# Pass three of a graph network: y in node order, edges tile by tile, two jobs moved from GpSimd to ScalarE

**Trace summary.** How to read it: one execution, slowest core, us unless ns; L and a number is a source line. 1 busy time by engine, 2 the same in 40 slices (tenths; PEclk the granted TensorE clock), 3 DMA queues, 4 the chain that set the end, 5 groups by cost and what they waited for, 6 DMA issues and landing times. The chain is left out here.

```text
span 1687.3 us, 44787 instructions
## 1 busy us (share of the span) xinstructions
PE 1539.3 (91%) x10714; PEld 1373.0 (81%) x10714; DVE 1277.8 (76%) x3977; ACT 1069.3 (63%) x2654; POOL 1162.4 (69%) x1600
## 2 busy tenths in 40 slices
PE   1699999999959999999469999999999999999996
PEld 1588888888738888888469999999999999999985
DVE  2699999999828888889436767777777777777765
ACT  0477777777727777777425666666666666666655
POOL 5588888888278888882287666666676666666421
PEclk9899999999969999999789999999999999999998
DMA  2599999999848999999554555555555555555431
GB/s 75 132 299 297 304 306 304 308 294 318 278 148 274 295 301 300 293 301 288 156 126 113 138 133 142 139 137 134 134 138 139 137 137 135 133 137 139 124 106 50
DMA packets 435212, 330.90 MB, mean 196 GB/s; under 512 B 147024, under 2 KB 350354, under 8 KB 435122
## 3 DMA queue, kind: packets, MB, share of 16 engines
q1 hardware_dynamic: 370658, 212.78, 44.2%
q10 hardware_dynamic: 45648, 78.54, 13.5%
q0 software_dynamic: 18816, 38.57, 9.1%
HBM read 188.25 MB, written 141.46 MB: 195 GB/s over the span
## 5 line engine op out<-in xcount | busy, mean ns | idle before, releaser
L981 POOL TENSOR_TENSOR node_in<-node_in,b2b_bc 128x512 f32<-128x512 f32 x98 | 128.6, 1312 | 220.2 <-PE banks L1012 220.1
L392 POOL DMA_INDIRECT erows<-x_tab,src_now x196 | 215.2, 1098 | 45.8 <-issue 35.1
L532 ACT ACTIVATE std<-mv,eps 128x4 f32<-128x4 f32 x196 | 58.1, 296 | 288.4 <-DVE mv L523 279.8
L392 POOL DMA_INDIRECT erows<-in_x_dram,src_now x196 | 206.0, 1051 | 48.6 <-issue 41.9
L392 POOL DMA_INDIRECT erows<-y_tab,src_now x196 | 202.2, 1032 | 46.5 <-issue 44.6
L356 ACT ACTIVATE part<-banks,omu_mean 128x128 f32<-128x128 f32 x392 | 122.6, 364 | 105.7 <-PE banks L326 82.0
L1151 DVE TENSOR_TENSOR aggT_lo<-banks,aggT_hi 128x512 fp32r<-128x512 f32 x98 | 67.8, 692 | 148.6 <-ACT aggT_hi L1096 148.6
L552 ACT ACTIVATE done<-val,nmr,rstd 128x128 f32<-128x128 f32 x392 | 161.1, 491 | 0.0
L1065 PE MATMUL banks<-w2b,node_hid 128*128 128x128 f32 x784 | 151.2, 274 | 1.0 <-DVE val L1147 1.0
L1066 PE MATMUL banks<-w2b,node_hid 128*128 128x128 f32 x784 | 151.6, 275 | 0.0
L368 DVE SCALAR_TENSOR_TENSOR mess_rows<-banks,u_mean,part 128x128 f32<-128x128 f32 x392 | 118.5, 344 | 41.7 <-ACT part L356 34.7
(11 more groups left out here) (192 smaller groups left out, 5084.8 us busy)
## 6 DMA issues: line engine op xcount, KB each, us to landing
window_rows<-messages SPq DMA_DIRECT2D x588, 64.0 KB
node_in<-in_x_dram SPq DMA_DIRECT2D x98, 256.0 KB
z_tab<-done SPq DMA_DIRECT2D x98, 256.0 KB
x_tab<-val ACTq DMA_DIRECT2D x98, 256.0 KB
node_in<-z_tab ACTq DMA_DIRECT2D x98, 256.0 KB
y_tab<-done ACTq DMA_DIRECT2D x98, 256.0 KB
node_in<-y_tab SPq DMA_DIRECT2D x98, 256.0 KB, 3.0
out_dram<-done SPq DMA_DIRECT2D x98, 256.0 KB, 2.3
```

Of the source, the lines that this page charges most:

```text
L392: pool.indirect_dma_start(erows[:, g.slot(8), v, :], None, table, IndirectOffsetOnAxis(ap=src_now[:, g.slot(8), v:v + 1], axis=0), bounds_ ...
L981: pool.tensor_tensor(node_in[:, n.slot(8), :, :], node_in[:, n.slot(8), :, :], b2b_bc[:, :].unsqueeze(1).to_broadcast([P, U, D]), ALU.add) ...
```

**Old kernel.**

| what | before |
|---|---|
| median of 3 runs | 1686.54 us |
| profiled execution | 1689.1 us, span 1687.3 us |
| TensorE busy over the span | 1539.3 us (91%) |
| VectorE, ScalarE, GpSimd busy | 1277.8, 1069.3, 1162.4 us |
| pass three, 840 to 1600 us: TensorE, VectorE, ScalarE, GpSimd | 743.25, 526.51, 458.58, 530.99 us |
| the same stretch: DMA share, rate | 0.51, 134 GB/s |
| pass two, 480 to 780 us: DMA share, rate | 0.92, 282 GB/s |

**Task.**

```python
x = _layernorm(x + _L0_gnn_ref(...))        # two convolutions: passes one and two, y
h = jnp.concatenate([x[row], edge_attr], axis=1)
h = jax.nn.relu(h @ W1a + b1a) @ W1b + b1b  # edges of pass three
s = jax.ops.segment_sum(h, col, num_segments=x.shape[0])
agg = s / jnp.maximum(cnt, 1.0)[:, None]
h2 = jnp.concatenate([x, agg, u[batch]], axis=1)
out = _layernorm(x + jax.nn.relu(h2 @ W2a + b2a) @ W2b + b2b)  # nodes of pass three
```

**Patch.** Pass two stores y in node order (512-byte rows, tile by tile) in place of four consecutive nodes for each partition, and pass three loads it so; the row numbers of y are then the node numbers. Edges of pass three are taken tile by tile (edge 128v + p), so the sources and inverse counts of pass three are transposed in that order, messages are stored tile by tile, and the attribute loads have one dimension less. GpSimd's two operations, the bias mean and the high part of the attributes, become one activation and a pair of activations on ScalarE, done one group ahead at the end of its step. The arithmetic that made the row numbers of y goes away.

```diff
-        y_tab = nc.dram_tensor("y_tab", (NODE_GROUPS * NODES, D), F32).ap()
+        y_tab = nc.dram_tensor("y_tab", (N, D), F32).ap()
...
+        def store_message_tiles(sp, g, out_rows, buffer, s_ms, s_part, s_put):
+
+            if g.real():
+                at = sp.snap(g.base()) if not g.static else g.base()
+                sp.wait_ge(s_ms, g.done(1))
+                if g.last():
...
+                else:
+                    sp.dma_start(out_rows[bass.ds(at, EDGES), :].rearrange("(v p) f -> p v f", p=P),
+                                 buffer[:, g.slot(4), :, :]).then_inc(s_put[g.slot(4)], 16)
...
                     if edges and g.static and g.number == 4:
                         weights_low(dve)
-                        rows_of_y(dve)
...
-                    store_nodes(act, n.back(4), y_tab, four_nodes, done, norm.s_y, s_put, placed=True)
+                    store_nodes(act, n.back(4), y_tab, tile_nodes, done, norm.s_y, s_put)
...
-                            sp.dma_start(attr_blocks[a * Q:(a + 1) * Q, g.slot(2), :].rearrange("j (v b i) -> j v b i", v=V, i=Q),
-                                         edge_attr[bass.ds(at, EDGES), a * Q:(a + 1) * Q].rearrange("(b j v) i -> j v b i", v=V, j=Q)
+                            sp.dma_start(attr_blocks[a * Q:(a + 1) * Q, g.slot(2), :].rearrange("j (b i) -> j b i", i=Q),
+                                         edge_attr[bass.ds(at, EDGES), a * Q:(a + 1) * Q].rearrange("(b j) i -> j b i", j=Q)
...
-                    store_messages(sp, g.back(4), messages[2], mess, s_ms, s_eput)
+                    store_message_tiles(sp, g.back(4), messages[2], mess, s_ms, s_part, s_eput)
...
-                    load_nodes(sp, n.back(-3), y_tab, four_nodes, s_x, s_T, placed=True)
+                    load_nodes(sp, n.back(-3), y_tab, tile_nodes, s_x, s_T)
...
-                        if g.follows(4):
-                            pool.wait_ge(s_ms, g.back(4).done(1))
                         if g.follows(2):
                             pool.wait_ge(s_eH, g.back(2).done(1))
-                        pool.wait_ge(s_aT, g.done(1))
-                        pool.tensor_tensor(b1b_mean[:, g.slot(4), :, :], b1b_bc[:, :].unsqueeze(1).to_broadcast([P, V, D]),
-                                           at_group(inv_all, g).unsqueeze(2).to_broadcast([P, V, D]), ALU.mult).then_inc(s_bm, 1)
-                        pool.tensor_copy(edgeT_hi[:, g.slot(2), 0:EDGES], rowsT[:, g.slot(2), :]).then_inc(s_ath, 1)
                         pool.wait_ge(s_ath, g.done(1))
...
+                def attr_high(act, g):
+
+                    if g.real():
+                        if g.follows(2):
+                            act.wait_ge(s_eH, g.back(2).done(1))
+                        act.wait_ge(s_aT, g.done(1))
+                        act.activation(edgeT_hi[:, g.slot(2), 0:EDGES], rowsT[:, g.slot(2), :], ACT.Copy).then_inc(s_ath, 1)
+                        if g.follows(4):
+                            act.wait_ge(s_ms, g.back(4).done(1))
+                        for v in range(V):
+                            a = act.activation(b1b_mean[:, g.slot(4), v, :], b1b_bc[:, :], ACT.Copy, scale=at_group(inv_all, g)[:, v:v + 1])
+                        a.then_inc(s_bm, 1)
+
+                if edges:
+                    attr_high(act, edge_group(0))
                 def step(g, n):
...
                             act.activation(node_hid[:, n1.slot(2), m, :], bank[5 + m][:, :], ACT.Relu, bias=c2_col[:, m:m + 1]).then_inc(s_hr, 1)
+                    attr_high(act, g.back(-1))
                 run_steps(act, LAG, 4, step, edges, nodes)
```

More of the change, by code:

```diff
@@ L196, in build @@
         src_y = sb("src_y", [P, G + 1, V], I32)
-        src_tile = sb("src_tile", [P, G + 1, V], I32)
-        src_row = sb("src_row", [P, G + 1, V], I32)
         u_all = sb("u_all", [P, G, V])
@@ L403, in store_messages @@
                              buffer[old:P, g.slot(4), :, :]).then_inc(s_put[g.slot(4)], 16)
+        def store_message_tiles(sp, g, out_rows, buffer, s_ms, s_part, s_put):
[3 more added lines that the diff above has]
+                if g.last():
+                    full, part = divmod(EDGES - NEW_IN_LAST, P)
+                    sp.dma_start(out_rows[at + full * P + part:at + (full + 1) * P, :], buffer[part:P, g.slot(4), full, :]).then_inc(s_part, 16)
+                    sp.wait_ge(s_part, 16)
+                    sp.dma_start(out_rows[bass.ds(at + (full + 1) * P, (V - 1 - full) * P), :].rearrange("(v p) f -> p v f", p=P),
+                                 buffer[:, g.slot(4), full + 1:V, :]).then_inc(s_put[g.slot(4)], 16)
+                else:
+                    sp.dma_start(out_rows[bass.ds(at, EDGES), :].rearrange("(v p) f -> p v f", p=P),
+                                 buffer[:, g.slot(4), :, :]).then_inc(s_put[g.slot(4)], 16)
         def finished(eng, *signals):
@@ L892, in third_phase @@
             s_eput = sems("mlp1_messages_stored", 4)
+            s_part = sem("mlp1_last_group_begun")
             s_aT = sem("mlp1_attributes_transposed")
@@ L951, in gpsimd @@
             def gpsimd(pool, edges, nodes):
-                top = pool.to_reg(NODE_GROUPS * NODES - 1)
+                top = pool.to_reg(N - 1)
                 def gather(g):
@@ L988, in gpsimd @@
                 if edges:
-                    pool.wait_ge(s_y_rows, 1)
+                    pool.wait_ge(s_mn, 1)
                     fetch_sources(pool, edge_group(0), s_idx, s_eT, src_y)
@@ L1194, in build @@
         s_sa = sem("sources_ready")
-        s_yr = sem("rows_of_y_step")
-        s_y_rows = sem("rows_of_y_ready")
         WEIGHTS = 15
@@ L1323, in _ @@
                 dve.memset(src_all[:, G:G + 1, :], 0)
+                dve.memset(src_y[:, G:G + 1, :], 0)
                 dve.wait_ge(s_pr, BOUNDS_T)
@@ L1404, in edge_means @@
                                   inv_by_tile, ALU.mult)
-            dve.tensor_copy(inv_all[:, :, :].rearrange("p g v -> p v g"), inv_by_tile)
+            by_tile = bank[4][:, 0:2 * V * G].rearrange("p (a v g) -> p a v g", a=2, v=V)
+            dve.tensor_copy(inv_all[:, :, :].rearrange("p g v -> p v g"), by_tile[:, 0, :, :])
+            dve.tensor_copy(src_y[:, 0:G, :].rearrange("p g v -> p v g"), by_tile[:, 1, :, :])
             dve.tensor_copy(dest_all[:, :, :].rearrange("p g v -> p v g"),
@@ L1413, in transpose_ends @@
                 pe.transpose(bank[3][:, v * G:(v + 1) * G], edge_inv[:, v:EDGES:V], ident[0:G, 0:G])
-                mm = pe.transpose(bank[3][:, (V + v) * G:(V + v + 1) * G], dst_f[:, HALO + v:HALO + EDGES:V], ident[0:G, 0:G])
+                pe.transpose(bank[3][:, (V + v) * G:(V + v + 1) * G], dst_f[:, HALO + v:HALO + EDGES:V], ident[0:G, 0:G])
+                pe.transpose(bank[4][:, v * G:(v + 1) * G], edge_inv[:, v * P:(v + 1) * P], ident[0:G, 0:G])
+                mm = pe.transpose(bank[4][:, (V + v) * G:(V + v + 1) * G], src_f[:, v * P:(v + 1) * P], ident[0:G, 0:G])
             mm.then_inc(s_pr, 1)
[L1417 to L1430, removed]
         def weights_low(dve):
```

**Forecast.** TensorE was taken to bound pass three before, with a ScalarE-VectorE loop nearly as long that the change would make the limit. 1686.5 + 90 + 4 - 1 gave about 1780 us, 8 times in 10 between 1758 and 1805.

**After the run.** The kernel now needs 12.5% more time.

The changed kernel takes 1896.59 us, the median of 4 runs, against 1688.11 us for the kernel before: 1.1246 times as long, with a 95% interval from 1.1189 to 1.1303, or 208 us more. Its profiled execution has a span of 1895.5 us.

The account below looks back on a forecast made before the run.

Parts of the forecast that it names:

- What GpSimd loses is no help, since it isn't in the ring: Pass three: taking two operations off GpSimd saves no time, as GpSimd is outside the ScalarE-VectorE chain of waits; no gain counted.
- The ring between ScalarE and VectorE: Pass three: chain from ScalarE's high part of rows through VectorE's moments and ScalarE's hidden activations, growing to some 9.1 us.
- the 0.95 us allowed: Pass three: three added ScalarE activations, 1.11 us a step, about 0.95 with overlapping ends and the last hundredth of slack.
- 0.93: Pass three: growth per step in us, with TensorE having to wait for the ScalarE-VectorE chain.
- That each step of this ring is released by the one before: Pass three: the ScalarE-VectorE chain has no slack, so ScalarE's 2.9 us of idle time cannot take up new work.
- 97 times the growth: Pass three: all 97 steps lengthen by 0.93 us each, about 90 us.
- some 90 us: Pass three: total cost of the three added activations on ScalarE, from 97 x 0.93 us.
- The allowance of 4 us for y in rows of 512 bytes in pass two: Pass two: storing y in 512-byte rows rather than 2 KB, with a DMA share of 0.92 already, costs 4 us.
- The 1 us for the row arithmetic: Start of the kernel: dropping the row arithmetic saves about 1 us.
- The transfers: Pass three: the attribute transfers are no help, with a DMA share of 0.51; no time counted.
- That TensorE alone might set the step and the activations fit in: Pass three, strongest opposing case: ScalarE has hidden slack, TensorE sets 8.17 us; about 1684 us; within 0.5% given 0.06.

**Why the prediction was wrong.**

The main cause of the 208 us is a new ring across three engines, a chain of waits that comes back to its start and has to be gone through once in each step. The change left the attributes' low part (a subtraction) on GpSimd but moved the high part that it needs (a copy) to the end of ScalarE's step; on GpSimd the windows' high part stands behind that wait, VectorE's low part of the windows stands behind the windows' high part, and everything that VectorE gives back to ScalarE stands behind that. Once through this ring took 10.81 us, and a step had taken 8.17 us. Moving the windows' high part ahead of GpSimd's wait, and nothing else, took the kernel from 1896.59 to 1727.62 us. Point by point:

- Slower was forecast, at 1780 us, and slower it was; but 1896.59 us lies far above the upper bound of 1805 us.
- The step that failed is "What GpSimd loses is no help, since it isn't in the ring". That was true of the kernel before. The change put GpSimd into a ring, through a line that the diff leaves as it is: its wait for the high part (s_ath), which had been a wait for its own work of a moment before, became a wait for another engine. Behind it stood the windows, in program order. In the changed kernel GpSimd waited 305.3 us for ScalarE between 1000 and 1600 us, a pair of engines that the waits of before do not have.
- The ring between ScalarE and VectorE, on which the forecast was built, exists: with GpSimd's windows out of the way it sets the step, at 8.79 us. Its growth was mis-sized, though. The three activations cost 0.89 us in it, close to the 0.95 us allowed, but the step grew by 0.62 us and not by 0.93, as the ring was not what set the 8.17 us of before. Without the activations its links there sum to 0.41 + 3.41 + 4.08 = 7.90 us, 0.27 us less. That each step of this ring is released by the one before was wrong where it closes. In the kernel before, ScalarE's next high part of the rows started 0.04 us behind the end of TensorE's transposes that it reads, in the median of the steps from 1000 to 1500 us; in the step read for the prediction it started at 1211.74, and the transposes, in the row below, ended at 1211.70. It started 1.27 us after the hidden activations did, where with the ring as the limit the next activation starts after 1.14 us. TensorE had no idle time from 900 to 1500 us there. So it set the step of before, and the ring had slack that no wait shows: some 0.13 us of it at this point. Where the rest of the 0.27 us lay was not told apart.

```profile
1211.32 0.38 PE L1005 MATMUL banks<-ident,erows 128*128 128x128 f32 x2
```

- The count of steps was off too: 97 times the growth. In total time the activations were worth 1727.62 - 1682.04 = 45.6 us, the kernel with the windows moved against that with both operations back on GpSimd, where some 90 us had been summed. Only 84 steps grew, by 0.65 us on average. The first 13 became 11.8 us shorter together: there GpSimd was the busiest engine in the kernel before (64.74 of 75.44 us), and what it loses does help.
- All three activations were priced as if they stood in the ring that sets the step. In the changed kernel's own ring only the attributes' high part does. With the bias means alone given back to GpSimd the kernel still took 1894.39 us.
- The allowance of 4 us for y in rows of 512 bytes in pass two did not come. The DMA share there rose from 0.92 to 0.96, yet in the traces of the five kernels with the new order pass three began between 828.8 and 833.5 us, and at 834.2 us in that of the kernel before. The 1 us for the row arithmetic can't be told apart in this. With both operations back on GpSimd the kernel took 1682.04 us, 0.9945 times the kernel before (0.9925 to 0.9966); in the one trace of each, 2.8 us of that lie before pass three and 4.1 us after the last edge group. Which part of the new order brings them was not tried.
- The transfers were rightly left out of the sum: the DMA share of pass three went from 0.51 to 0.41, since the same bytes had more time.
- That TensorE alone might set the step and the activations fit in, which was given 1684 us, did not happen, although TensorE did set the 8.17 us. In the changed kernel it waited for the low part of the windows in each step, 1.8 us on average (100.5 us in 55 waits between 1000 and 1600 us).

Within the ring the largest new term is VectorE's low part of the windows, 1.53 us from start to start where the operation by itself lasts 0.55 us. It ran beside GpSimd's sum of y and the bias in each step, because both start as the windows' high part ends. With the sum moved to another place it lasted 0.56 us again. That contention is therefore shown, but its share of the 208 us isn't measured by itself: that kernel met another ring, of 10.23 us, and took 1888.01 us.

The Trainium skill, "SBUF — State Buffer", in "SBUF: two separate sides", describes the port pair that VectorE and GpSimd share as an exclusive lock, held for a whole instruction by whichever starts first, and counts among its users a VectorE operation with two SBUF inputs against a GpSimd operation that reads SBUF. The traces agree: the low part of the windows, with both inputs in SBUF, started 0.07 us behind the sum and ended 0.42 us behind the sum's end, while the sum lasted no longer than elsewhere (1.25 us, and 1.30 us in the kernel before).

**What to carry to other kernels.**

When a producer moves to another engine and its consumer stays, ask what stands behind the consumer in its own program: each of those operations now waits for the other engine's program order, and a ring may close that no engine's busy time shows. Write down the new cross-engine waits, follow each through the programs until it comes back to its start, and sum the links from start to start. Here the links of the changed kernel's trace gave 8.81 us a step and about 1730 us for the kernel with the windows moved, before it ran; it took 8.79 us in the step shown and 1727.62 us. Where an engine gets a new wait, put ahead of it in its program whatever others wait for and is ready already.

**What the runs showed of the hardware that was not expected.**

- VectorE's low part of the windows, with two inputs in SBUF, went from 0.55 to 1.60 us beside a sum of GpSimd (128x512, 1.25 us), and no view of waits says so: the time stands in the duration of the instruction. GpSimd's small copy behind the sum (L379) then lasted 0.51 us in each of 46 steps, where it takes 0.18 us in the kernel before (L381); in the step shown it ended at 1310.64, 0.05 us behind the low part. VectorE's low part of the nodes (L1140 before, L1165 after), which reads one input from PSUM, began in the middle of the same sum in the kernel before and took 0.69 us, and 0.65 us apart from it in the changed kernel.
- In the changed kernel TensorE's granted clock fell within some steps. Busy time by stretch (PE, PEld, DVE, ACT, POOL, then the granted clock, DMA share and GB/s) for two stretches of the changed kernel, the second after one of the idle times of 2.4 us:

```profile
1301.40:1308.20 6.80, 6.80 (x48) 6.10 (x47) 3.55 (x15) 5.09 (x14) 1.28 (x2) 1.00 0.30 86
1311.90:1314.90 3.00, 3.00 (x11) 2.55 (x10) 1.81 (x9) 0.98 (x4) 0.99 (x1) 0.50 0.37 107
```

The level of 1.00 is 2.4 GHz, that of 0.50 is 1.2 GHz. Between 1000 and 1600 us neither VectorE, ScalarE nor GpSimd waited for a product of TensorE by the view of waits, so these stretches cost nothing there. The kernel with GpSimd's sum moved took 1888.01 us at a mean granted clock of 0.973, where the kernel before had 0.974.
